# Window sums carried on chip, a wider MLP pipeline, and an earlier last node tile

## The edit

Three things. In the MLP, layers one and two each get two PSUM buffers, the three layers of a group run two steps apart instead of one, and its store is issued six steps after its load instead of three. In the second stage the sums of the last window are added to those of the next on TensorE: VectorE makes a 0/1 matrix that moves rows by the distance between the windows' first nodes, one fp32 matmul adds the moved sums into the open PSUM group, and the window is written with a plain DMA that ScalarE issues; GpSimd keeps only its gathers. Last, the last node tile has PSUM banks of its own (those of the queries) and starts two steps after the tile in front instead of four.

```diff
+        ps_first = [ps_t[n][:, 0:2 * P] for n in range(2)]
+        ps_second = [ps_q[n][:, 0:2 * P] for n in range(2)]
-            straight_pipeline(groups, [(0, load_radial), (3, store_parts)])
+            straight_pipeline(groups, [(0, load_radial), (6, store_parts)])
...
-            straight_pipeline(groups, [(2, silu3), (1, silu2), (0, silu1)])
+            straight_pipeline(groups, [(4, silu3), (2, silu2), (0, silu1)])
...
-                after(pe, h1_ready, g)
-                pe.matmul(ps_hidden[0], w["mlp1"][:, :], radial[:, g % 4, :], start=True, stop=True).then_inc(hidden1, 1)
+                after(pe, h1_ready, g - 1)
+                pe.matmul(ps_first[g % 2], w["mlp1"][:, :], radial[:, g % 4, :], start=True, stop=True).then_inc(hidden1, 1)
...
-            straight_pipeline(groups, [(2, layer3), (1, layer2), (0, layer1)])
+            straight_pipeline(groups, [(4, layer3), (2, layer2), (0, layer1)])
...
-        starts.append(max(math.ceil(windows_done) + 6, starts[-1] + 4 if starts else 0))
+        starts.append(max(math.ceil(windows_done) + 6, starts[-1] + (2 if t == node_tiles - 1 else 4) if starts else 0))
...
+        def front(t):
+            return q_banks[:, 0, :] if t == last_tile else ps_b[:, 2, :]
+
+        def back(t):
+            return q_banks[:, 1, :] if t == last_tile else ps_b[:, 3, :]
...
-            def add_window(k):
-                if k % 2 == 0:
-                    return
-                v = k // 2
-                pool.wait_ge(sums_ready, v + 1)
-                after(pool, scattered[0], 16 * v)
-                first_node = pool.value_load(w["src_base"][0:1, v:v + 1], min_val=0, max_val=w["last_base"])
-                pool.dma_start(dram["att_sum"][0][bass.ds(first_node, P), :], window_sums[:, v % 2, :],
-                               accum_op=ALU.add).then_inc(scattered[0], 16)
-
-                straight_pipeline(blocks, [(1, gather_sorted), (5, add_window)])
-                pool.wait_ge(scattered[0], 16 * blocks // 2)
+                straight_pipeline(blocks, [(1, gather_sorted)])
...
+            def shift_sums(k):
+                v = k // 2
+                if k % 2 == 0 or v == 0:
+                    return
+                after(dve, summed, k - 3)
+                dve.tensor_scalar(shifted[:, v % 2, :], w["iota_f"][:, :], step[:, v:v + 1], None,
+                                  ALU.is_equal).then_inc(shift_to_ready, 1)
...
+            def store_window(k):
+                if k % 2 == 0:
+                    return
+                v = k // 2
+                act.wait_ge(sums_ready, v + 1)
+                after(act, scattered[0], 16 * v)
+                first_node = act.value_load(w["src_base"][0:1, v:v + 1], min_val=0, max_val=w["last_base"])
+                act.dma_start(dram["att_sum"][0][bass.ds(first_node, P), :], window_sums[:, v % 2, :]).then_inc(scattered[0], 16)
...
+                carried = k % 2 == 1 and v > 0
                 for u in range(t):
                     last = pe.matmul(ps_window, near[:, k % 6, u, :], m[:, k % 2, u, :],
-                                     start=(k % 2 == 0 and u == 0), stop=(k % 2 == 1 and u == t - 1))
+                                     start=(k % 2 == 0 and u == 0), stop=(k % 2 == 1 and u == t - 1 and not carried))
+                if carried:
+                    pe.wait_ge(shift_to_ready, v)
+                    last = pe.matmul(ps_window, shifted[:, v % 2, :], window_sums[:, (v - 1) % 2, :], start=False, stop=True)
                 last.then_inc(summed, 1)
```

More of the change, by code:

```diff
@@ L344, in build_project @@
         ps_last = ps_q[1][:, 0:buckets]
-        ps_hidden = [ps_t[n][:, 0:2 * P] for n in range(2)]
+        ps_first = [ps_t[n][:, 0:2 * P] for n in range(2)]
+        ps_second = [ps_q[n][:, 0:2 * P] for n in range(2)]
         ps_third = ps_kv
@@ L607, in silu1 @@
                 after(act, hidden2, g - 1)
-                act.activation(h1[:, g % 2, :], ps_hidden[0], ACT.Silu, scale=float(RB) ** -0.5).then_inc(h1_ready, 1)
+                act.activation(h1[:, g % 2, :], ps_first[g % 2], ACT.Silu, scale=float(RB) ** -0.5).then_inc(h1_ready, 1)
             def silu2(g):
@@ L612, in silu2 @@
                 after(act, hidden3, g - 1)
-                act.activation(h2[:, g % 2, :], ps_hidden[1], ACT.Silu,
+                act.activation(h2[:, g % 2, :], ps_second[g % 2], ACT.Silu,
                                scale=SILU_2MOM * float(HID) ** -0.5).then_inc(h2_ready, 1)
@@ L707, in layer1 @@
                 pe.wait_ge(radial_in[g % 4], 16 * (g // 4 + 1))
-                after(pe, h1_ready, g)
-                pe.matmul(ps_hidden[0], w["mlp1"][:, :], radial[:, g % 4, :], start=True, stop=True).then_inc(hidden1, 1)
+                after(pe, h1_ready, g - 1)
+                pe.matmul(ps_first[g % 2], w["mlp1"][:, :], radial[:, g % 4, :], start=True, stop=True).then_inc(hidden1, 1)
             def layer2(g):
                 pe.wait_ge(h1_ready, g + 1)
-                after(pe, h2_ready, g)
-                pe.matmul(ps_hidden[1], w["mlp2"][:, :], h1[:, g % 2, :], start=True, stop=True).then_inc(hidden2, 1)
+                after(pe, h2_ready, g - 1)
+                pe.matmul(ps_second[g % 2], w["mlp2"][:, :], h1[:, g % 2, :], start=True, stop=True).then_inc(hidden2, 1)
             def layer3(g):
@@ L794, in build_attention @@
         ones = s.sb("ones", [2, P], F32R)
-        bias_hi = s.sb("bias_hi", [2, D], F32R)
         bias = s.sb("bias", [2, D], F32R)
+        shifted = s.sb("shifted", [P, 2, P])
+        step = s.sb("step", [P, tiles // W])
+        own_place = s.sb("own_place", [P, 1])
         minus_base = s.sb("minus_base", [P, tiles // W])
@@ L799, in build_attention @@
         s_out = s.sb("s_out", [P, D])
+        bias_hi = s_out[0:2, :].bitcast(F32R)
         q_window = s.sb("q_window", [P, 3, 2 * HD])
@@ L814, in build_attention, with s_rows @@
         ps_window = ps_b[:, 1, 0:AW]
-        ps_front = ps_b[:, 2, :]
-        ps_back = ps_b[:, 3, :]
+        last_tile = node_tiles - 1
+        q_banks = ps_q[:, 0, :, :].rearrange("p (c u) n -> p c (u n)", c=2)
+        def front(t):
+            return q_banks[:, 0, :] if t == last_tile else ps_b[:, 2, :]
+        def back(t):
+            return q_banks[:, 1, :] if t == last_tile else ps_b[:, 3, :]
+        def s_rows(t):
+            return near[:, 0, :, :].rearrange("p u n -> p (u n)") if t == last_tile else s_out[:, :]
         part_in = [s.sem(f"part_in{n}") for n in range(2)]
@@ L819, in build_attention @@
         wf_in, ones_ready, minus_ready, weight_ready = (s.sem(n) for n in ("wf_in", "ones_ready", "minus_ready", "weight_ready"))
+        step_ready, shift_to_ready = s.sem("step_ready"), s.sem("shift_to_ready")
         (empty_ready, den_ready, rden_ready, a_ready, a_turned, aT_ready, multiplied1, r1T_ready,
@@ L1023, in add_residual @@
                 dve.wait_ge(multiplied2, t + 1)
-                dve.scalar_tensor_tensor(out=w["xh"][:, order[t], :], in0=ps_back, scalar=0.0, in1=w["xh"][:, order[t], :],
+                dve.scalar_tensor_tensor(out=w["xh"][:, order[t], :], in0=back(t), scalar=0.0, in1=w["xh"][:, order[t], :],
                                          op0=ALU.max, op1=ALU.add).then_inc(x2_ready, 1)
@@ L1040, in vector_program @@
             if windowed:
+                dve.tensor_tensor(shifted[:, 0, :], w["ident"][:, :], w["iota_f"][:, :], ALU.mult).then_inc(step_ready, 1)
+                dve.tensor_tensor(step[:, 1:], w["src_base"][:, 1:], w["src_base"][:, 0:tiles // W - 1],
+                                  ALU.subtract).then_inc(step_ready, 1)
+                dve.wait_ge(step_ready, 1)
+                dve.tensor_reduce(own_place[:, :], shifted[:, 0, :], AX.X, ALU.add).then_inc(step_ready, 1)
+                dve.wait_ge(step_ready, 3)
+                dve.tensor_scalar(step[:, 1:], step[:, 1:], -1.0, own_place[:, 0:1], ALU.mult, ALU.add).then_inc(step_ready, 1)
+                dve.wait_ge(step_ready, 4)
                 dve.tensor_scalar(ones[:, :], w["ident"][0:2, :], 0.0, 1.0, ALU.mult, ALU.add).then_inc(ones_ready, 1)
@@ L1048, in vector_program @@
                 timetable(steps, [(6, on_tile, scales), (3, on_block, score_edges), (0, on_block, find_near),
-                                  (5, on_tile, add_residual), (1, on_tile, normalise_sums), (3, on_block, weigh_values)])
+                                  (5, on_tile, add_residual), (1, on_tile, normalise_sums), (3, on_block, weigh_values),
+                                  (3, on_block, shift_sums)])
             else:
@@ L1111, in copy_aT @@
                 after(act, multiplied1, t)
-                act.copy(aT[:, :, :].rearrange("p c n -> p (c n)"), ps_front[:, 0:HD]).then_inc(aT_ready, 1)
+                act.copy(aT[:, :, :].rearrange("p c n -> p (c n)"), front(t)[:, 0:HD]).then_inc(aT_ready, 1)
             def relu1(t):
@@ L1117, in relu1 @@
                 for c in range(4):
```

(31 more changed lines are left out.)

## The program it belongs to

```python
h = relu(layernorm(x))
K, Q, V = h @ Wk + bk, h @ Wq + bq, h @ Wv + bv            # 8 heads of 32
att = exp(einsum("ehd,ehd->eh", Q[src], K[dst]) / sqrt(32))
agg = segment_sum(att / segment_sum(att, src)[src] * V[dst], src)
x = x + h + relu(relu(relu(agg) @ Wa + ba) @ Wf + bf)
h = relu(layernorm(x))                                      # s_tab: h times W_up
w = mlp4(silu(mlp3(silu(mlp2(silu(mlp1(edge_attr_8)))))))   # the MLP on edges
x = x + lin_out(segment_sum(products(w, h[src], edge_attr_4), dst))
```

## The kernel as it stood

| | |
|---|---|
| median of the timed runs | 3997.44 us |
| profiled execution: its time, its span | 4033.86 us, 4032.2 us |
| granted TensorE clock, mean | 0.962 |
| busy share of the span: TensorE, VectorE, ScalarE, GpSimd | 88%, 74%, 41%, 64% |
| one pass of a window-sum matmul (128x264, fp32), mean | 399 ns |
| MLP on edges, first to last third-layer matmul | 607.2 to 1165.6 us |
| gathers of the second stage, first to last | 1177.9 to 2322.5 us |

### Its profile

One profiled execution on the slowest core, in us unless ns is written; L12 is line 12 of the kernel. 1 busy time (PEld: TensorE's weight loads), 2 busy tenths in 40 slices (PEclk: granted clock), 3 DMA queues, 4 the chain that ended last, 5 costly groups with the idle time before them and its releaser, 6 DMA issues. The chain is left out here.

```text
span 4032.2 us, 78641 instructions
## 1 busy us (share of the span) xinstructions
PE 3535.8 (88%) x21830; PEld 2942.5 (73%) x21942; DVE 2974.6 (74%) x7216; ACT 1636.9 (41%) x3650; POOL 2584.8 (64%) x2597
## 2 busy tenths in 40 slices
PE   8669877777768998988899859999999999999977
PEld 7437664444446777777777739999999999999966
DVE  8787652222237888888888839999999999999953
ACT  0002226666643445544554523333333333333347
POOL 0777777777727777777777716666666666666620
PEclk7799999999989999999999979999999999999989
DMA  1109983333348888888888837888888888888868
GB/s 48 44 2 308 279 225 93 94 100 101 101 144 235 232 236 238 239 238 231 234 237 237 233 99 213 217 219 219 214 220 218 217 216 220 217 216 218 221 184 287
DMA packets 387472, 780.44 MB, mean 194 GB/s; under 512 B 109010, under 2 KB 167570, under 8 KB 386948
## 3 DMA queue, kind: packets, MB, share of 16 engines
q0 software_dynamic: 182784, 485.87, 45.8%
q1 hardware_dynamic: 188388, 269.05, 22.1%
q10 hardware_dynamic: 15904, 20.63, 1.5%
HBM read 550.52 MB, written 224.77 MB: 192 GB/s over the span
## 5 line engine op out<-in xcount | busy, mean ns | idle before, releaser
L1600 POOL DMA_INDIRECT ms_node<-s_tab,ms_lane_send x784 | 802.0, 1023 | 598.2 <-DVE ms_prods L1727 477.9
L649 POOL DMA_INDIRECT record<-w_record,w_spot x784 | 768.5, 980 | 339.4 <-issue 237.8
L914 POOL DMA_INDIRECT at_rows<-kv_tab,at_record x784 | 782.5, 998 | 302.3 <-issue 279.8
L1843 PEld LDWEIGHTS ms_ps_m<-ms_near_y,ms_prods 128*128 128x128 f32 x6272 | 795.9, 191 | 45.4 <-issue 0.2
L1843 PE MATMUL ms_ps_m<-ms_near_y,ms_prods 128*128 128x96 f32 x6272 | 814.6, 273 | 0.0
L1759 ACT ACTIVATE ms_dot<-ms_node,ms_lane_y 128x128 f32<-128x128 f32 x784 | 313.5, 400 | 946.8 <-DVE ms_dot L1705 915.6
L1722 DVE TENSOR_TENSOR ms_prods<-ms_ps_w,ms_node 128x384 f32<-128x384 f32 x784 | 429.6, 548 | 0.0
L1192 PE MATMUL at_ps_b<-at_m,at_near 128*128 128x264 f32 x1568 | 403.4, 399 | 0.8 <-DVE at_m L1002 0.8
L1720 DVE TENSOR_TENSOR ms_prods<-ms_ps_w,ms_node 128x256 f32<-128x256 f32 x784 | 329.3, 420 | 68.4 <-PE ms_ps_m L1843 66.3
L1822 PE MATMUL ms_ps_w<-w_mlp_hi,ms_h_parts 128*128 128x512 f32 x784 | 344.4, 439 | 24.4 <-DMA ms_h_parts<-parts 23.9
L1192 PEld LDWEIGHTS at_ps_b<-at_m,at_near 128*128 128x128 f32 x1568 | 294.1, 199 | 43.2 <-DVE at_m L1002 1.2
(11 more groups left out here) (200 smaller groups left out, 7228.0 us busy)
## 6 DMA issues: line engine op xcount, KB each, us to landing
msg_sum<-ms_sums POOLq DMA_DIRECT2D x112, 512.0 KB
ms_h_parts<-parts SPq DMA_DIRECT2D x196, 256.0 KB
at_q_window<-q_split SPq DMA_DIRECT2D x112, 256.0 KB, 4.4
msg_sum<-w_zeros SPq DMA_DIRECT2D x50, 512.0 KB
ou_tot<-msg_sum SPq DMA_DIRECT2D x50, 512.0 KB, 5.2
parts<-pj_hT_hi SPq DMA_DIRECT2D x98, 256.0 KB, 2.2
parts<-pj_hT_lo SPq DMA_DIRECT2D x98, 256.0 KB, 2.2
att_sum<-at_window_sums POOLq DMA_DIRECT2D x112, 132.0 KB
```

The costliest lines, as they stand in the source:

```text
L649: pool.indirect_dma_start(dram["record"], bass.IndirectOffsetOnAxis(ap=w["spot"][:, t:t + 1], axis=0), w["record"][:, t, :], None).then_in ...
L914: pool.indirect_dma_start(rows[:, k % 4, u, :], None, dram["kv_tab"], bass.IndirectOffsetOnAxis(ap=record[:, k % 4, u, 1:2], axis=0)).then ...
L1600: pool.indirect_dma_start(node[:, n, :, :].rearrange("p m c -> p (m c)"), None, dram["s_tab"], bass.IndirectOffsetOnAxis(ap=lane_send[:, k ...
L1843: return pe.matmul(ps_m[b][:, bass.ds(offset + first, PAD + SPAN)], prods[:, k % 4, product, :], places, start=False, stop=(k % W == W - 1 ...
```

## Measured

Slower: a run takes 0.68% more time than it did.

In the first measurement the changed kernel takes 4026.65 us, the kernel before 3997.09 us (medians of four runs each): a ratio of 1.0068, 95% interval 1.005 to 1.0087, so 30 us slower where 128 us less was forecast. Measured again later beside the kernel before, it took 4024.63 us against 4024.84 us, a ratio of 0.9997, interval 0.9982 to 1.0012. The changed kernel is the same in both; it is the kernel before that differs, and why is not known. The profiled execution of before (4033.86 us) was 31 us longer than the longest of its first timed runs (4002.63 us), so the two profiled spans, 4032.2 and 4034.0 us, hide the difference, and the stages are compared instead.

What follows compares the result with a forecast made beforehand. The prediction took the MLP to end the first stage and GpSimd to pace the second, with TensorE the next limit. Savings of 50 + 73 + 7 - 2 = 128 us gave 3869 us, range 3830 to 3908 us.

Steps and rivals of the forecast that it cites:

- GpSimd sets the pace of the second stage: Second stage: 784 gathers and some 111 window additions fill 1144.6 us; without the additions up to 150 us less.
- TensorE becomes the limit, at 9.55 us a window, as its modelled ends overstate its load: Second stage: a window falls from 10.2 to 9.55 us, about 73 us saved, half of what GpSimd gives up.
- The carried matmul adds 0.5 us, the 0/1 matrix 0.2 us: Second stage, each window: estimated extra time of 0.5 us on TensorE and 0.2 us on VectorE.
- The store on ScalarE: Second stage: ScalarE's waits in the store, named only as lengthening the chain in the slower outcome, without its own size.
- the way to a slower kernel: Second stage: carried matmul and ScalarE's store waits make a window 10.8 us, 65 us more in all; 4005 us, chance 0.02.
- The MLP saves about 50 us and then the record scatters end the first stage: First stage: at 2.0 to 2.3 us a group the MLP ends by about 1060 us; scatters then bound, near 50 us saved.
- The last node tile two steps earlier saves 7 us: End of the second stage: the last tile, 15.6 us behind the one before, starts two steps earlier, saving about 7 us.
- The new setup operations cost 1 to 2 us: Setup operations added by the change: 1 to 2 us more, counted as 2 us in the sum.

## Looking back

### Why the prediction was wrong

The main cause: the second stage became 63 us longer, where 73 us less was forecast. Freeing GpSimd of its accumulating additions was worth almost nothing, because the chain of the other engines was already as long as GpSimd's work, and what took the additions' place was put on that chain. Measured from the first gather to the last window's copy, the stage took 1159.8 us with the wider MLP alone, 1150.1 us with the additions taken away and nothing in their place, 1166.5 us with ScalarE's store alone, 1197.3 us with the carry alone, and 1214.4 us with both (1223.5 us in the first profile of the same kernel). So the freeing gave 10 us, the store cost 16 us, the carry 47 us, and the two together 64 us. The first is hardly more than the 9 us by which two executions of one kernel differ. The other three are borne out by the timed medians, all on one chip: 3961.92 us with nothing in the additions' place, 3985.33 us with the store, 4009.62 us with the carry, 4024.63 us with both.

- **"GpSimd sets the pace of the second stage."** This is the step that failed. GpSimd did issue its DMAs for 1144.6 us with hardly a wait for another engine or a DMA (25 us in all), and that was read as the limit. But an engine that hardly waits only shows that its buffers come free in time. Whether others wait for it is read at its consumers: before the change VectorE waited 10.5 us in the whole stage for gathered rows, and TensorE's waits ended with VectorE's weighing (44.0 us between 1300 and 2200 us) and ScalarE's copy of the turned matrix (40.2 us). With GpSimd freed and nothing added these waits were still 41.9 and 39.4 us, and a window took 10.24 us instead of 10.29 us: the relief was worth 0.05 us a window. One wait that hangs on the gathers did shrink: ScalarE's for edge records, whose buffers the gathers hold, from 63.2 to 30.7 us in those 900 us; that ScalarE waited less there did not make the window shorter by more than this. The Trainium skill, in Perfetto Trace Analysis, Optimization Strategy, says to find the gaps of the engine and determine what each is waiting for; done for TensorE before the change, this gives the two waits above, and no wait on a gather.

- **"TensorE becomes the limit, at 9.55 us a window, as its modelled ends overstate its load."** The engine was named rightly, in part, and its room was overrated. TensorE was busy 90% of a window of 10.2 us before, and the other 10% was read as waiting that GpSimd's relief would take out. It was waiting for VectorE and ScalarE, in a fixed order on each engine, and it stayed. That TensorE alone sets the pace is not shown: doing the carried matmul a second time, an estimated 0.44 us of issue in a window and 49 us in all, made the stage only 13 to 22 us longer (1236.8 us against the changed kernel's two profiles). The pace fits a chain through TensorE, VectorE and ScalarE: the first added matmul lengthened it by about all of its own time, the second by a quarter to a half.

- **"The carried matmul adds 0.5 us, the 0/1 matrix 0.2 us."** The size was right for the pair: the carry alone made a window 0.47 us longer. The error was to let the freed GpSimd pay for it. With the matmul alone taken out of the changed kernel the stage took 1174.5 us instead of 1214.4 us, so the matmul is most of the carry's price. What the 0/1 matrix costs beside it (1174.5 us against 1166.5 us with the store alone, 8 us) is within the spread of one kernel.

- **The store on ScalarE** had no price in the sum; it stood only in the sentence on the way to a slower kernel. It costs 16 us of the stage, 23 us by the timed medians: with the store alone ScalarE waited 31.6 us for its own issue of the address load and the DMA, and 17.8 and 5.7 us for the last store to land, between 1300 and 2200 us, none of which it did without. Issued by GpSimd instead, with the carry in place, the stage took 1198.7 us instead of 1214.4 us.

- **"The MLP saves about 50 us and then the record scatters end the first stage."** The mechanism held: 2.15 us a group (421.0 us / 196) inside the forecast 2.0 to 2.3 us, the MLP done at 1006.0 us, the last scatter out at 1112.1 us, the second stage begun 51.8 us earlier than in the profile of before. The wider MLP alone took 3980.36 us against 4019.25 us, 39 us less. In the first measurement (3997.09 us before, 4026.65 us after) it may have been worth less. In the changed kernel's profile from there the MLP began at 585.0 us, and the profile of before has it at 607.2 us; since the kernel before ends its first stage with the MLP, 22 us earlier would be 22 us off its time, while the changed kernel begins its second stage at about 1126 us either way. That would leave about 30 us for the MLP and fits the kernel before, which took 3997 us in that measurement and 4019 to 4025 us in the later ones. But it is only argued: no trace of one of those shorter executions of the kernel before exists, and the later traces have the MLP begin anywhere from 594.0 to 607.3 us. Why the kernel before was 22 to 28 us shorter at first stays open.

- **"The last node tile two steps earlier saves 7 us."** Right: the last tile's bias matmul follows after 7.1 us instead of 15.6 us, 8.5 us less.

- **"The new setup operations cost 1 to 2 us."** No run singles this term out. From the last record scatter's start to the first gather it is 14.0 us in the changed kernel and 13.4 us with the wider MLP alone, so what there was of it is under 1 us there.

The sum by the traces: 52 us less from the first stage and 8 us less from the last tile against 63 us more from the windows, in all 3 us more. This fits the later measurement, where the two kernels took the same time (4024.84 and 4024.63 us). If the first stage gave 22 us less in the first measurement, it is 25 us more, where 30 us was measured. The way to a slower kernel had been named in the prediction with the right parts (a longer chain from the carry, ScalarE's waits in the store; 65 us more, 4005 us), and slower was given a chance of 2%.

### What to carry to other kernels

An engine that issues without a gap is not the limit by that alone: look at who waits for what it delivers, and then take the work away and put nothing in its place, which shows the distance to the next limit. Relief is worth no more than that distance. Where the next limit lies close by, as here, work that is moved onto it costs more than the relief gives. Price each destination of moved work by its own run, the small DMA issue on an in-order engine too, before its gain is counted.

### What the runs showed of the hardware

Moving a window's sums from GpSimd cost it 1027 ns with accumulation and 580 ns as a plain DMA of the same 128 x 264 tile (medians of the issues in the kernel before and in the run with the plain store on GpSimd). On ScalarE, in the kernel after, the issue of the plain DMA took 343 ns, after 281 ns for the load of its address and 147 ns of register operations (medians).

TensorE's mean granted clock in the second stage differed between the runs. Windows from 1300 to 2200 us, with neither carry nor store:

```profile
1300.00:2200.00 900.00, 816.91 (x4589) 649.67 (x4590) 748.55 (x1050) 450.05 (x1251) 603.77 (x617) 0.98 0.76 224
```

with the carry alone:

```profile
1300.00:2200.00 900.00, 824.49 (x4555) 657.09 (x4555) 730.59 (x1086) 429.59 (x1198) 582.39 (x589) 0.97 0.73 214
```

in the kernel after:

```profile
1300.00:2200.00 900.00, 815.81 (x4441) 650.97 (x4440) 714.98 (x1062) 423.16 (x1171) 571.34 (x577) 0.95 0.75 222
```

and with the carried matmul twice:

```profile
1300.00:2200.00 900.00, 830.89 (x4578) 666.34 (x4577) 709.64 (x1059) 423.44 (x1162) 564.89 (x573) 0.97 0.74 220
```

A mean of 0.95 is 90 us of these 900 us at 1.2 GHz instead of 2.4 GHz (0.05 x 900 / 0.5), 0.98 is 36 us, 0.97 is 54 us. With the carry alone that is some 18 us more at the lower level than with neither, which took 9 us from TensorE (an estimate from these means, which are rounded to 0.01). The carry's 47 us are therefore mostly not clock. The changed kernel had 0.96 when it was profiled again, and its stage was then 9 us shorter, so one kernel's clock differs by 0.01 from execution to execution. Whether the second copy of the matmul raised the clock, as 0.97 against 0.95 and 0.96 may suggest, is not shown by its one trace.
